# A residual recurrence on one core: its prologue put in another order, with the input product summed in two parts

## The chip, the cores and the metric

The kernel runs on one core of a Trainium2 chip. The metric is the device time of one execution, in microseconds (us), as the median of several runs. TensorE (PE) multiplies, VectorE (DVE) and GpSimd (POOL) do elementwise work, ScalarE (ACT) does the tanh, and SyncE (SP), ACT and POOL issue DMA transfers. Each engine runs its own list of instructions, and semaphores order the lists among one another.

## The reference, cut to what matters

```python
# x: (4, 512, 256)   cond: (4, 256)   weight, Wx, Wh: (256, 256)   b: (256,)
ys  = cond / sqrt(256)
d   = rsqrt(einsum('bi,io->bo', ys*ys, weight*weight) + 1e-8)        # "energy", then "demod"
lin = einsum('bsi,io->bso', x * ys[:, None, :], weight) * d[:, None, :]
x2  = x + lin
xp  = einsum('ntd,dh->nth', x2, Wx) + b                              # "input product"
h   = cond
for t in range(512):
    h = tanh(xp[:, t] + h @ Wh)
    out[:, t] = x2[:, t] + h
```

The recurrence is 512 steps long, one after another, and each step is one product with a 256x256 matrix for four sequences.

## The kernel before

Everything is kept transposed: 256 features are two halves of 128 partitions (`HALVES`), and tokens lie along the columns. Time is cut into 32 blocks of 16 steps. A block of x is 16 tokens of 4 sequences, 64 columns for each half.

**A step.** `recurrence` adds h @ Wh into the PSUM tile `z_all`, which already holds that step's xp. It has 16 calls of `matmul`, each with 32 columns of weights (`by_tiles`, line 216, puts four of them side by side on column tiles of the array). ACT then applies tanh, one half at a time. The profile shows a weight load and a matmul for each pass of a call, and an f32 call takes two passes, so a step is 32 pairs of a load and a matmul. This text counts PE's program in such pairs.

**Work between the steps.** In each step PE gets one more piece of work: a transpose of the next x (step 0), the linear product into `lin_ps` (steps 5 and 6), a transpose of the output (step 7), the input product into `input_ps` (steps 9 and 10), and in the rest 512 columns of zeros into `idle_ps` (`stream_zeros`), whose result nobody reads. DVE makes `xs_t`, `lin_t`, `x2_next`, the sums, and writes `input_ps` plus the bias into `z_all` (`seed`). A middle block has 588 pairs (16 x 32, twice 32 for the products, and 12 others). The last block has 527, since it has no next x.

**How the program is laid out.** `blocks` writes block 0 out, then one loop body for blocks 1 to 30, then block 31 written out. So block 0, the body and block 31 are three separate stretches of code.

**The prologue** is what stands ahead of block 0, and all of the change lies in it. PE's list before is, in order: 16 matmuls of zeros that open `z_all`; 1280 columns of zeros; two small transposes of cond; 1408 columns of zeros; the transpose of the first x (line 211); the energy product (`energy_ps`, which lies in the bank of `input_ps`; line 219); the linear product in four calls on the whole array (`whole_array_piece`, line 228), of which each is two passes; 1536 columns of zeros; the input product, in four such calls; 1024 columns of zeros. That is 78 pairs. DVE makes ys and its square, copies cond into h, squares w0 (line 392), then `take_x` (lines 346 and 347), energy (395), `lin_t` (351), `x2_next` (355), and the four seeds (370). POOL makes the constants, issues the transfer of Wh (195) and computes demod = energy to the power -0.5 (199). ACT issues the transfers of w0 and Wx, and SP those of cond, x, bias and the second x.

Of the kernel before, what the change touches and what calls it, by code (L numbers as in the profile page):

```python
# [7 lines left out]
ALU = mybir.AluOpType  # L8
# [27 lines left out]
def build_cond_residual_rnn(nc, x, cond, w0, wx, wh, bias, out):  # L36
# [14 lines left out]
    with ctx:  # L51
# [134 lines left out]
        @block_ctx.gpsimd  # L186
        def _(pool):
            nc.gpsimd.memset(ident[:], 0.0).then_inc(ident_zeroed, 1)
            nc.gpsimd.memset(minus_half[:], -0.5).then_inc(minus_half_set, 1)
            pool.wait_ge(ident_zeroed, 1)  # L190
            nc.gpsimd.affine_select(out=ident[:], in_=ident[:], compare_op=ALU.not_equal, fill=1.0,
                                    base=0, pattern=[[-1, P]], channel_multiplier=1).then_inc(ident_ready, 1)

            nc.gpsimd.memset(h_t[:, :, 0:PAD + (L - 1) * B], 0.0).then_inc(h_padded, 1)
            pool.dma_start(wh_sb[:], split_rows(wh)).then_inc(wh_loaded, DMA)

            pool.wait_ge(minus_half_set, 1)
            pool.wait_ge(energy_ready, 1)
            nc.gpsimd.tensor_tensor(demod[:], energy[:], minus_half[:], ALU.pow).then_inc(demod_ready, 1)

        @block_ctx.tensor
        def _(pe):
# [24 lines left out]
            def whole_array_piece(dst, weights, tokens, half, k):  # L227
                return nc.tensor.matmul(dst[:, half * N:(half + 1) * N], weights[:, k, half * P:(half + 1) * P],  # L228
                                        tokens[:, k].rearrange("p b t -> p (b t)"),
                                        start=(k == 0), stop=(k == HALVES - 1))  # L230

# [10 lines left out]
            stream_zeros(1280)  # L242
# [7 lines left out]
            stream_zeros(1408)  # L250
            pe.wait_ge(x_first_loaded, HALVES * DMA)
            transpose_x(1)

            pe.wait_ge(ys_sq_ready, 1)
            pe.wait_ge(w0_sq_ready, 1)
# [5 lines left out]

            pe.wait_ge(xs_ready, 1)
            for half, k in PIECES:
                last = whole_array_piece(lin_ps, w0_sb, xs_t, half, k)
            last.then_inc(lin_summed, 1)
            stream_zeros(1536)
            pe.wait_ge(wx_loaded, DMA)
            pe.wait_ge(x2_ready, 1)
            for half, k in PIECES:
                last = whole_array_piece(input_ps, wx_sb, x2_next, half, k)  # L270
            last.then_inc(input_summed, 1)
            pe.wait_ge(wh_loaded, DMA)
            pe.wait_ge(h_padded, 1)
            stream_zeros(1024)
# [59 lines left out]
        def _(dve):  # L334
# [14 lines left out]
            def make_x2(n):  # L349
                dve.wait_ge(lin_summed, n)  # L350
                nc.vector.tensor_tensor(cut(lin_t, 0, L), rows(lin_ps[:, 0:HALVES * N]), per_column(demod), ALU.mult)\  # L351
                    .then_inc(lin_ready, 1)
                dve.wait_ge(lin_ready, n)
                dve.wait_ge(x_t_ready, n)
                nc.vector.tensor_tensor(x2_next[:], lin_t[:], x_t[:], ALU.add).then_inc(x2_ready, 1)  # L355
# [32 lines left out]
            for half in range(HALVES):  # L388
# [3 lines left out]
            nc.vector.tensor_tensor(w0_sq[:], w0_sb[:], w0_sb[:], ALU.mult).then_inc(w0_sq_ready, 1)  # L392
            take_x(1)
            dve.wait_ge(energy_summed, 1)
            nc.vector.tensor_scalar(energy[:].rearrange("p h b -> p (h b)"), energy_ps, EPS, None,
                                    ALU.add).then_inc(energy_ready, 1)
            dve.wait_ge(demod_ready, 1)
            make_x2(1)
            dve.wait_ge(x2_ready, 1)
            keep_x2(0, HL)  # L400
            dve.wait_ge(z_opened, 1)
            dve.wait_ge(input_summed, 1)
            dve.wait_ge(bias_loaded, DMA)
            for parity in range(2):
                seed(parity, 0, HL)
# [40 lines left out]
        def _(act):  # L446
            act.dma_start(w0_sb[:], split_rows(w0)).then_inc(w0_loaded, DMA)
            act.dma_start(wx_sb[:], split_rows(wx)).then_inc(wx_loaded, DMA)

# [37 lines left out]
```

## Time and profile before

| | us |
|---|---|
| median of 3 runs | 385.13 |
| lowest, highest | 384.68, 385.96 |
| the profiled execution, its own time | 385.64 |
| its span, first to last instruction | 383.9 |
| start of block 0's first step in it | 13.33 |

The profiled execution is one more run of the same kernel, 0.51 us above the median. Of its time, 1.74 us lie outside the span. All start times below count from the span's start.

### The profile page before, as it was taken

The numbers are of one execution on the slowest core, as the hardware profiler recorded it, in microseconds if no ns is written. First come the engines' busy times: TensorE is split into PE (matmuls) and PEld (weight loads), VectorE is DVE, ScalarE is ACT, GpSimd is POOL, SyncE is SP. The second block draws the span as 40 slices with busy tenths as digits, with TensorE's granted clock in tenths as the row PEclk, the third lists the DMA queues.
The fourth block names the chain that finished last, engine by engine and source line by source line (L and its number), as shares of the span: only waits on it lengthen the run. The fifth ranks groups of instructions, "written<-read, shape, count | busy, mean of one in ns | idle before, by whom it ended". The sixth has DMA issues, their size and how long they took to land.

```text
span 383.9 us, 41755 instructions
## 1 busy us (share of the span) xinstructions
PE 362.6 (94%) x18834; PEld 244.8 (64%) x18834; DVE 117.2 (31%) x615; ACT 157.9 (41%) x1026; POOL 3.4 (1%) x10
## 2 busy tenths in 40 slices
PE   6987799999999999999999999999999999999974
PEld 3666587666666666666666666666666666666643
DVE  2211232332333332332333332332333332332310
ACT  1122234444444444444444444444444444444431
POOL 3000000000000000000000000000000000000000
PEclk9999999999999999999999999999999999999995
DMA  3000000000000000000000000000000000000000
GB/s 96 10 3 12 12 8 14 14 8 13 14 14 14 7 13 14 14 8 13 14 14 13 7 13 14 14 8 13 14 14 14 7 14 14 13 9 12 7 10 10
DMA packets 9625, 5.23 MB, mean 14 GB/s; under 512 B 837, under 2 KB 9545, under 8 KB 9609
## 3 DMA queue, kind: packets, MB, share of 16 engines
q1 hardware_dynamic: 8984, 4.20, 3.8%
q10 hardware_dynamic: 544, 0.52, 0.4%
q8 instruction: 14, 0.23, 0.2%
q0 software_dynamic: 80, 0.26, 0.2%
q14 instruction: 3, 0.02, 0.0%
HBM read 2.89 MB, written 2.10 MB: 13 GB/s over the span
## 4 chain that ended last, share of the span: by engine, by line
PE 93%; issue 4%; DMA 1%; ACT 0%; SPq 0%; DVE 0%; DVEq 0%
PE z_all L219 59%; PE idle_ps L206 20%; PE lin_ps L219 5%; PE input_ps L219 4%; PE rows_ps L211 2%; PE rows_ps L214 2%; DMA x_rows<-in_x_dram 1%; PE input_ps L228 0%; PE lin_ps L228 0%; ACT h_t L458 0%; SPq L158 0%; SPq L164 0%; DVE sum_t L363 0%; DVE out_rows L376 0%; DVEq L441 0%
## 5 line engine op out<-in xcount | busy, mean ns | idle before, releaser
L219 PEld LDWEIGHTS z_all<-h_t,wh_sb 128*32 128x32 f32 x16384 | 204.8, 115 | 124.6 <-ACT h_t L458 101.7
L219 PE MATMUL z_all<-h_t,wh_sb 128*32 128x4 f32 x16384 | 249.9, 179 | 13.4 <-issue 9.2
L458 ACT ACTIVATE h_t<-z_all 128x4 f32<-128x4 f32 x1024 | 156.4, 174 | 219.7 <-PE z_all L219 217.3
L206 PE MATMUL idle_ps<-zeros 128*32 128x512 bf16 x336 | 134.9, 406 | 0.0
L370 DVE TENSOR_SCALAR z_all<-input_ps,bias_t 128x16 f32<-128x16 f32 x256 | 49.0, 238 | 161.5 <-ACT h_t L458 159.2
L206 PEld LDWEIGHTS idle_ps<-zeros 128*32 128x32 bf16 x336 | 34.5, 104 | 2.4 <-issue 2.1
L351 DVE TENSOR_TENSOR lin_t<-lin_ps,demod 128x128 f32<-128x128 f32 x32 | 9.3, 292 | 77.3 <-PE lin_ps L219 75.5
L219 PE MATMUL lin_ps<-xs_t,w_sb 128*32 128x64 f32 x992 | 27.6, 230 | 0.0
L219 PE MATMUL input_ps<-x_next,wx_sb 128*32 128x64 f32 x992 | 26.9, 229 | 0.0
L363 DVE TENSOR_TENSOR sum_t<-x_now,h_t 128x32 f32<-128x32 f32 x128 | 21.4, 208 | 8.5 <-ACT h_t L458 8.5
L219 PEld LDWEIGHTS lin_ps<-xs_t,w_sb 128*32 128x32 f32 x992 | 18.9, 115 | 0.2
L219 PEld LDWEIGHTS input_ps<-x_next,wx_sb 128*32 128x32 f32 x992 | 18.3, 117 | 0.0
L358 DVE COPY x_now<-x_next 128x64 f32<-128x64 f32 x64 | 12.5, 195 | 4.3
L211 PE MATMUL rows_ps<-ident,x_rows 128*128 128x128 f32 x32 | 11.1, 346 | 2.4 <-DMA x_rows<-in_x_dram 2.4
L214 PE MATMUL rows_ps<-ident,sum_t 128*128 128x128 f32 x32 | 10.9, 342 | 0.8 <-DVE sum_t L363 0.8
L376 DVE COPY out_rows<-rows_ps 128x128 f32<-128x128 f32 x32 | 9.1, 284 | 5.0 <-PE rows_ps L214 5.0
L346 DVE TENSOR_TENSOR xs_t<-rows_ps,ys 128x128 f32<-128x128 f32 x32 | 9.0, 280 | 2.9 <-PE rows_ps L211 2.9
L355 DVE TENSOR_TENSOR x_next<-lin_t,x_t 128x128 f32<-128x128 f32 x32 | 9.3, 292 | 1.1
L347 DVE COPY x_t<-rows_ps 128x128 f32<-128x128 f32 x32 | 9.0, 280 | 0.0
L211 PEld LDWEIGHTS rows_ps<-ident,x_rows 128*128 128x128 f32 x32 | 4.6, 143 | 3.8 <-DMA x_rows<-in_x_dram 3.2
L214 PEld LDWEIGHTS rows_ps<-ident,sum_t 128*128 128x128 f32 x32 | 4.6, 142 | 1.5 <-DVE sum_t L363 0.9
L228 PEld LDWEIGHTS input_ps<-x_next,wx_sb 128*128 128x128 f32 x8 | 1.8, 328 | 0.8 <-issue 0.8
(27 smaller groups left out, 15.0 us busy)
## 6 DMA issues: line engine op xcount, KB each, us to landing
x_rows<-in_x_dram SPq DMA_DIRECT2D x64, 32.0 KB
out_dram<-out_rows SPq DMA_DIRECT2D x64, 32.0 KB
w_sb<-in_L_cond_weight_dram ACTq DMA_DIRECT2D x1, 256.0 KB, 2.7
wx_sb<-in_L_cond_Wx_dram ACTq DMA_DIRECT2D x1, 256.0 KB, 3.0
wh_sb<-in_L_cond_Wh_dram POOLq DMA_DIRECT2D x1, 256.0 KB, 4.6
cond_rows<-in_cond_dram SPq DMA_DIRECT2D x1, 4.0 KB
bias_t<-in_L_cond_b_dram SPq DMA_DIRECT2D x1, 1.0 KB, 4.2
```

Of the source, the lines that this page charges most:

```text
L206: nc.tensor.matmul(idle_ps[0:Q, 0:n], zeros[:, 0:Q], zeros[:, 0:n], start=True, stop=True, tile_position=(0, 0))
L211: nc.tensor.transpose(xt_ps, x_rows[:, slot, :], ident[:]).then_inc(x_transposed, 1)
L214: nc.tensor.transpose(out_ps, sum_t[:].rearrange("p h b t -> p (h b t)"), ident[:]).then_inc(out_transposed, 1)
L219: last = nc.tensor.matmul(dst[Q * q:Q * (q + 1), :], weights[:, at:at + Q], moving, tile_position=(0, Q * q), **flags)
L346: nc.vector.tensor_tensor(cut(xs_t, 0, L), rows(xt_ps), per_column(ys), ALU.mult).then_inc(xs_ready, 1)
L351: nc.vector.tensor_tensor(cut(lin_t, 0, L), rows(lin_ps[:, 0:HALVES * N]), per_column(demod), ALU.mult)\
L355: nc.vector.tensor_tensor(x2_next[:], lin_t[:], x_t[:], ALU.add).then_inc(x2_ready, 1)
L358: nc.vector.tensor_copy(cut(x2_now, lo, hi), cut(x2_next, lo, hi)).then_inc(x2_kept, 1)
L363: last = nc.vector.tensor_tensor(sum_t[:, half, :, lo:hi], x2_now[:, half, :, lo:hi], h, ALU.add)
L370: last = nc.vector.tensor_scalar(dst[:, :, PAD:SLOT], src[:, parity, lo // 2:hi // 2], bias_t[:, half:half + 1], None, ALU.add)
L376: nc.vector.tensor_copy(out_rows[:], out_ps).then_inc(out_rows_ready, 1)
L458: nc.scalar.activation(h_t[:, half, h_at:h_at + B], z_columns(s % 2, half, z_at, z_at + B), ACT.Tanh).then_inc(h_ready[half], 1)
```

## The change

PE computes the energy ahead of the first transpose of x; w0 is squared half on DVE and half on POOL; Wh is fetched over ACT's queue instead of POOL's; both products of the prologue go by column tiles; and the input product is summed in two parts, first Wx times x (as soon as x is there), then Wx times `lin_t`, instead of Wx times their sum. The banks are opened for this by a product of zeros. The zero columns go from 5248 in all to 2304. The seeds are now written ahead of `x2_next` and its copy.

```diff
@@ gpsimd
-            pool.dma_start(wh_sb[:], split_rows(wh)).then_inc(wh_loaded, DMA)
+            pool.wait_ge(w0_loaded, DMA)
+            nc.gpsimd.tensor_tensor(w0_sq[:, 1], w0_sb[:, 1], w0_sb[:, 1], ALU.mult).then_inc(w0_sq_ready, 1)
@@ tensor
-            def whole_array_piece(dst, weights, tokens, half, k):
-                return nc.tensor.matmul(dst[:, half * N:(half + 1) * N], weights[:, k, half * P:(half + 1) * P],
-                                        tokens[:, k].rearrange("p b t -> p (b t)"),
-                                        start=(k == 0), stop=(k == HALVES - 1))
-            stream_zeros(1280)
+            stream_zeros(1024)
...
-            stream_zeros(1408)
-            pe.wait_ge(x_first_loaded, HALVES * DMA)
-            transpose_x(1)
-
+            stream_zeros(512)
             pe.wait_ge(ys_sq_ready, 1)
-            pe.wait_ge(w0_sq_ready, 1)
+            pe.wait_ge(w0_sq_ready, HALVES)
...
             last.then_inc(energy_summed, 1)
-
+            pe.wait_ge(x_first_loaded, HALVES * DMA)
+            transpose_x(1)
+            stream_zeros(256)
+            pe.wait_ge(w0_loaded, DMA)
             pe.wait_ge(xs_ready, 1)
             for half, k in PIECES:
-                last = whole_array_piece(lin_ps, w0_sb, xs_t, half, k)
+                last = piece_of_product(lin_ps, w0_sb, xs_t, half, k)
             last.then_inc(lin_summed, 1)
-            stream_zeros(1536)
+
+
             pe.wait_ge(wx_loaded, DMA)
-            pe.wait_ge(x2_ready, 1)
+            pe.wait_ge(x_t_ready, 1)
+            pe.wait_ge(energy_ready, 1)
+            by_tiles(input_ps[:, 0:HALVES * N], zeros, 0, zeros[:, 0:HALVES * N], start=True, stop=True)
             for half, k in PIECES:
-                last = whole_array_piece(input_ps, wx_sb, x2_next, half, k)
+                by_tiles(input_ps[:, half * N:(half + 1) * N], wx_sb[:, k], half,
+                         x_t[:, k].rearrange("p b t -> p (b t)"), start=False, stop=True, skip_group_check=True)
+            stream_zeros(256)
+            for k in range(HALVES):
+                pe.wait_ge(lin_ready, k + 1)
+                for half in range(HALVES):
+                    last = by_tiles(input_ps[:, half * N:(half + 1) * N], wx_sb[:, k], half,
+                                    lin_t[:, k].rearrange("p b t -> p (b t)"), start=False, stop=True,
+                                    skip_group_check=True)
             last.then_inc(input_summed, 1)
+            stream_zeros(256)
             pe.wait_ge(wh_loaded, DMA)
             pe.wait_ge(h_padded, 1)
-            stream_zeros(1024)
@@ vector
-            nc.vector.tensor_tensor(w0_sq[:], w0_sb[:], w0_sb[:], ALU.mult).then_inc(w0_sq_ready, 1)
-            take_x(1)
+            nc.vector.tensor_tensor(w0_sq[:, 0], w0_sb[:, 0], w0_sb[:, 0], ALU.mult).then_inc(w0_sq_ready, 1)
             dve.wait_ge(energy_summed, 1)
...
+            take_x(1)
+            dve.wait_ge(lin_summed, 1)
             dve.wait_ge(demod_ready, 1)
-            make_x2(1)
+            for half in range(HALVES):
+                factor = demod[:, half].rearrange("p (b o) -> p b o", o=1).broadcast_to([P, B, L])
+                nc.vector.tensor_tensor(lin_t[:, half], rows(lin_ps[:, half * N:(half + 1) * N]), factor, ALU.mult)\
+                    .then_inc(lin_ready, 1)
+            dve.wait_ge(z_opened, 1)
+            dve.wait_ge(bias_loaded, DMA)
+            dve.wait_ge(input_summed, 1)
+            for parity in range(2):
+                seed(parity, 0, HL)
+            dve.wait_ge(lin_ready, HALVES)
+            dve.wait_ge(x_t_ready, 1)
+            nc.vector.tensor_tensor(x2_next[:], lin_t[:], x_t[:], ALU.add).then_inc(x2_ready, 1)
             dve.wait_ge(x2_ready, 1)
             keep_x2(0, HL)
-            dve.wait_ge(z_opened, 1)
-            dve.wait_ge(input_summed, 1)
-            dve.wait_ge(bias_loaded, DMA)
-            for parity in range(2):
-                seed(parity, 0, HL)
@@ scalar
             act.dma_start(wx_sb[:], split_rows(wx)).then_inc(wx_loaded, DMA)
+            act.dma_start(wh_sb[:], split_rows(wh)).then_inc(wh_loaded, DMA)
```

PE's prologue is 157 pairs long after the change: 16 that open `z_all`, 6 of zero columns, 2 for cond, 32 for the energy, 1 for x, 32 for the linear product, 4 that open the bank, and 32 for each part of the input product.

## Rows read from the trace of the kernel before

**Rows 1.** The page: the granted clock in 40 slices of the span.
```profile
PEclk9999999999999999999999999999999999999995
```

**Rows 2.** The chain that ended last, first 20 us: start, length, what.
```profile
1.92 4.61 DMA x_rows<-in_x_dram
```

**Rows 3.** Timeline of the prologue: start, length, engine, line, what [idle before <-releaser].
```profile
3.46 0.69 DVE L392 TENSOR_TENSOR w_sq<-w_sb 128x512 f32<-128x512 f32 x1
6.58 0.47 PE L211 MATMUL rows_ps<-ident,x_rows 128*128 128x128 f32 x1 [2.43 <-DMA x_rows<-in_x_dram]
6.98 0.61 PE L219 MATMUL input_ps<-ys_sq,w_sq 128*32 128x4 f32 x32
...
7.52 1.97 PE L228 MATMUL lin_ps<-xs_t,w_sb 128*128 128x64 f32 x8
...
7.99 1.68 POOL L199 TENSOR_TENSOR demod<-energy,minus_half 128x8 f32<-128x8 f32 x1 [5.40 <-DVE energy L395]
...
9.70 0.29 DVE L351 TENSOR_TENSOR lin_t<-lin_ps,demod 128x128 f32<-128x128 f32 x1 [1.87 <-POOL demod L199]
...
10.82 1.97 PE L228 MATMUL input_ps<-x_next,wx_sb 128*128 128x64 f32 x8
...
12.88 0.67 DVE L370 TENSOR_SCALAR z_all<-input_ps,bias_t 128x16 f32<-128x16 f32 x4 [2.34 <-PE input_ps L228]
...
13.33 0.80 PE L219 MATMUL z_all<-h_t,wh_sb 128*32 128x4 f32 x32
```

**Rows 4.** Timeline of block 0, steps 5 to 7 and 10.
```profile
18.18 0.45 PEld L219 LDWEIGHTS lin_ps<-xs_t,w_sb 128*32 128x32 f32 x16
18.23 0.64 PE L219 MATMUL lin_ps<-xs_t,w_sb 128*32 128x64 f32 x16
...
20.54 0.50 PE L219 MATMUL z_all<-h_t,wh_sb 128*32 128x4 f32 x24 [0.76 <-issue]
...
24.00 0.32 PE L219 MATMUL z_all<-h_t,wh_sb 128*32 128x4 f32 x9 [0.57 <-issue]
```

**Rows 5.** Waits: engine, line, waited for: us in total, times, longest.
```profile
PE z_all L219 <- issue: 9.2, 11, 1.6
```

**Rows 6.** DMA queues in 18.05 to 18.10 and 21.65 to 21.70: packets, MB, share.
```profile
q8 instruction: 1, 0.02, 130.6%
...
q8 instruction: 1, 0.02, 115.1%
```

**Rows 7.** DMA queues in 3.0 to 3.2 and 4.5 to 5.0.
```profile
q10 hardware_dynamic: 67, 0.07, 95.7%
...
q1 hardware_dynamic: 185, 0.03, 35.0%
```

**Rows 8.** The issue of Wh's transfer: bytes, us from issue to landing.
```profile
wh_sb<-in_L_cond_Wh_dram POOLq DMA_DIRECT2D x1, 256.0 KB, 4.6
```

**Rows 9.** Groups by shape, first 16 us: POOL's widest operation.
```profile
L191 POOL TENSOR_SCALAR_AFFINE_SELECT ident<-ident 128x128 f32<-128x128 f32 x1 | 0.3, 291 | 0.2 <-POOL ident L188 0.2
```

**Rows 10.** Busy time by stage: stretch, its length, engines' busy us, granted clock, DMA share.
```profile
19.78:48.50 28.72, 22.25 (x908) 17.76 (x907) 5.47 (x28) 7.70 (x49) 0.00 (x0) 1.00 0.03 9
48.50:62.00 13.50, 13.50 (x589) 10.84 (x588) 3.65 (x19) 5.01 (x32) 0.00 (x0) 1.00 0.03 10
62.00:364.50 302.50, 298.49 (x16465) 197.34 (x16464) 100.94 (x532) 136.34 (x897) 0.00 (x0) 1.00 0.04 12
...
372.00:383.90 11.90, 6.15 (x231) 4.42 (x231) 0.63 (x3) 2.34 (x15) 0.00 (x0) 0.53 0.05 14
```

**Rows 11.** The zero columns, 512 a call, in 48.5 to 61.9 and 62.5 to 364: busy us, mean ns.
```profile
L206 PE MATMUL idle_ps<-zeros 128*32 128x512 bf16 x11 | 6.4, 577 | 0.0
...
L206 PE MATMUL idle_ps<-zeros 128*32 128x512 bf16 x279 | 105.0, 376 | 0.0
```

**Rows 12.** Timeline of the last block: two pauses of PE.
```profile
370.31 0.17 PE L219 MATMUL z_all<-h_t,wh_sb 128*32 128x4 f32 x1 [1.21 <-issue]
...
378.05 0.29 PE L219 MATMUL z_all<-h_t,wh_sb 128*32 128x4 f32 x9 [0.60 <-issue]
```

More of the change, by code:

```diff
@@ L352, in make_x2 @@
                     .then_inc(lin_ready, 1)
-                dve.wait_ge(lin_ready, n)
+                dve.wait_ge(lin_ready, n + 1)
                 dve.wait_ge(x_t_ready, n)
```

## The prediction

> **What bounds the kernel now.** I read the chain of waits first. In its first 20 us it starts with one wait for the first x, whose data land at 6.53 us [rows 2], and from there on it is PE's own list nearly without a gap. The timeline of the prologue shows what that list is [rows 3]: transpose at 6.58, energy at 6.98, eight whole-array passes of the linear product in 1.97 us, zero columns until `x2_next` is there, eight passes of the input product in 1.97 us, seeds at 12.88, first step at 13.33. So from the landing of x to the first step there are 6.8 us, and each part of them moves the end one for one, since 512 steps stand in a row behind it. `lin_t` waits 1.87 us at 9.70 for demod, which POOL began at 7.99 and needed 1.68 us for [rows 3]; the linear product ended at 9.49, so that wait cost only 0.2.
>
> Behind the prologue two more things set the pace. The first is PE's program itself. PE pauses with nothing to wait for: 11 times, 9.2 us [rows 5], as at 20.54 and 24.00 [rows 4]. About 2.5 us ahead of each such restart one packet of 16 KB passes on the queue named instruction (18.05, 21.65) [rows 6]. Counting pairs from the start, the pauses stand at pairs 347, 475 and so on, every 126 or so: 16 KB of program each, called a page here. From the packet times I infer: when PE enters page n, page n+1 is asked for; the packet shows 1.05 us later, and the code can be used 3.5 us after the request. Executing a page at the early pace takes 3.15 us, so in blocks 0 and 1 PE runs at the fetch's pace, about 3.75 us a page (28.72 us between 19.78 and 48.50 hold 22.25 busy ones [rows 10]). The loop body is then present, and the pauses stop until the last block, whose code is new again [rows 12].
>
> The second is PE's clock. A call of 512 zero columns takes 577 ns on average between 48.5 and 61.9, and 376 between 62.5 and 364 [rows 11], although the column of the granted clock shows 1.00 in both [rows 1, 10]. A middle block takes 13.3 us before 62 (588 pairs in 13.5 us), and 302.5/28 = 10.8 us after it [rows 10]. I read this as the 1.2 GHz level until 62 us and 2.4 GHz from there on; near the end the column itself drops to 0.53 [rows 10]. Each block that runs at the low level costs 2.5 us. Ahead of the rise PE had run without a pause since 48.0.
>
> **The change part by part.** Clock times assume x lands at 6.53 as before.
>
> *Energy earlier.* w0 is squared at 3.46 [rows 3]. Half the columns on DVE take half of 0.69, 0.35 us. POOL's half, 256 columns of a two-input product, the trace doesn't show. Nearest rows: POOL's 128-column operation took 0.29 us [rows 9], so 0.58 for 256 is my value; the upper bound is that plus the whole of demod's 1.68, 2.3 us. Energy from its start to demod's start is 7.99 - 6.98 = 1.0 us, demod 1.68. With 0.58: energy starts on PE at 4.1, demod is ready at 6.8. With 2.3: 5.8 and 8.5. `lin_ps` is complete at 8.6 (below), so either way POOL is hidden. If POOL took more than about 2.4 us, the energy would hold back the transpose of x behind it in PE's list, one for one. The Trainium skill (GPSIMD Engine Reference, section 3.1) speaks against this part: elementwise work is about twice as slow there as on VectorE. [...]
>
> The energy's 32 pairs leave the stretch after x. The 256 zero columns in their place run while DVE makes `xs_t`. That was already hidden before: the linear product started at 7.52 because `xs_t` was ready then. So the start stays at 7.52: gain 0. It also takes away the demod wait, which counts below.
>
> *Linear product by column tiles.* Before: 1.97 us from 7.52. After: 32 pairs. In block 0, at the same clock level, 16 such pairs issue in 0.45 us, and the last matmul ends 0.19 later (0.64 for the group) [rows 4]. So it issues until 8.42 and is complete at 8.61.
>
> *Opening the bank, and Wx times x.* Four pairs of 128 bf16 columns side by side, 0.11 us (a quarter of a 512-column call, of which 577 ns [rows 11] include some 150 that the next call overlaps); then 32 pairs, 0.90 us: until 9.43. x_t has long been copied. The 256 zero columns take 0.21: 9.64.
>
> *Wx times lin_t.* DVE has its halves at about 8.86 and 9.1 (a half is under the whole's 0.29 [rows 3]), before PE asks at 9.64. Another 0.90 us, then 0.19 until the last result: 10.73. Before, the input product ended at 10.82 + 1.97 = 12.79. Gain 2.06 us. Bounds: no zero columns wait on anything else, so it can't be more than 0.2 better; if the two products' pairs ran as slowly as the fastest pace of the pages (3.75/126 = 30 ns a pair instead of 28) it is 0.2 worse.
>
> *Seeds first, x2 later.* Seeds to the first step stays 0.09 + 0.45. `x2_next` and its copy now come behind the seeds, 0.5 us of DVE, done about 12.0; DVE's next turn is after step 1 at about 12.4. Hidden; if not, the seeds of steps 2 and 3's far half come later by the overlap, and PE waits for them only from step 2 on.
>
> *Wh over ACT's queue.* POOL loses its issue, ACT gains one of about 0.5 us ahead of its table load, 9 us before its first tanh. Wh needed 4.6 us from its issue [rows 8] and is wanted at about 11: hidden. The open point is x. While q10 (w0 and Wx) moves 67 packets in 0.2 us at 95.7% of the engines, q1 (SP's, with x) moves none, and it gets through only later, 185 packets from 4.5 to 5.0 [rows 7]. Wh now adds 256 KB to q10, some 0.8 us at that rate; but the transfers that POOL's queue had in progress from 3.5 to 5 are gone. I take 0, with bounds of 0.8 us either way, one for one on the end.
>
> *What the longer prologue does to the pages.* The prologue grows from 78 to 157 pairs, 0.63 of a page. The second page is entered at pair 95, which moves from the first step (13.3) back into Wx times x (9.0); its successor is there by 12.6, before it is needed. The third page is entered in step 1 at +1.6 from the first step, so the fourth can be used at +5.1; PE gets there at +5.0. Before, that restart came at +7.2, but 81 pairs further on, which is 2.4 us at the fetch's pace; this balances within 0.4. The seven pages behind it are the same in number, and the loop's second pass starts 35.2 us after the first step as before. I take 0, with -0.6 (the page in which the loop begins was asked for 1.3 us late, and less of that may remain) to +0.4.
>
> In the last block the same shift costs something. Its first new page is entered 25 pairs in instead of 106, so the three restarts come 81 pairs earlier, and 123 pairs remain behind the last one instead of 42. Before, the block took 14.6 us (364.5 to 379.1). After: 0.4 + 3.66 + 3.73 + 4.0 to the third restart (gaps as measured between the requests and restarts, two of which are [rows 12]), then 123 pairs, 3.1 us at the low level: 14.9. Cost 0.3, with bounds of 0 and 0.7 (a fourth page reached just at the end).
>
> The Trainium skill (Runtime: NRT & Kernel Launch, Instruction fetch mechanics) has the 16 KiB pages, but calls their crossing mostly hidden. The trace disagrees by its 9.2 us of pauses. By the rule the 0.3 would be 0 and the sum 0.3 us lower.
>
> **Sum.** -2.06 + 0 + 0.3 = -1.8 us. Against the profiled execution's 385.64 that is 383.9; the median of the runs lies 0.5 lower, so I forecast a median of 383.4.
>
> **Rivals.**
>
> *Forecast (0.50):* 383.4, with its own range of 382.4 to 384.4 from the bounds above.
>
> *The clock rises later by up to a block (0.15):* the pauses and PE's pieces shift against whatever decides on the clock. The four runs of before differ by 1.3 us, half a block at the low level, so such a shift exists. 383.4 + 1.3 to 2.5 = 384.7 to 385.9.
>
> *It rises much later (0.10), the rival with the other sign:* two blocks more at the low level cost 5.0 us: 388.4. It turns to slower when the rise comes about 1.2 blocks later, where 1.2 x 2.5 eats the gain and the 1.2 us of tolerance begins at 1.2 more. For it: the rise came late before too, in block 2, and I have only one profile that shows where. Against it: the narrow spread of the runs.
>
> *It rises earlier (0.12):* half a block to one block, 380.9 to 382.1. More isn't to be had, because up to the end of block 1 the page fetch and not the clock sets the pace. For it: the last pause moves from step 15 of block 1 to step 12. The Trainium skill (TensorE: Matmul & The Clock Gate, Part 1) would have sustained work release the clock, which a fuller prologue might do at once; here PE was busy without a pause from 6.58 to 19.78 and its calls kept their slow length, so the trace disagrees.
>
> *x lands later, behind Wh (0.13):* 0.7 to 2 us lost, 384.1 to 385.4; the change then shows as no difference. For it the empty q1 in [rows 7], against it that x also had to share with POOL's transfers before.
>
> **How the numbers follow.** A measurement of this kernel tells apart about 0.3%, 1.2 us: faster is below 383.97, slower above 386.3. Faster: 0.45 of the forecast's 0.50, the early rise's 0.12, 0.02 of late x, together 0.59. Slower: the much later rise and a little of the one before, 0.12. Same: the remaining 0.29. The range leaves out the far end of the early rise and the much later one: 381.2 to 386.4.
>
> **What would show it.** Right: demod ready before the linear product is complete; linear product complete 1.1 us after its start; first step at 11.3 us; the loop's second pass at about 46.5; three pauses in the last block, the last one with some 123 pairs behind it. Wrong: x landing after 7.2; the transpose of x waiting for the energy; a PE pause in step 0 or 1; zero columns that turn from 577 to 376 ns in another block than block 2.

## The result: faster, by more than forecast

| | before | changed |
|---|---|---|
| median of 4 runs each, us | 384.9 | 379.13 |
| lowest, highest | 383.55, 385.96 | 378.95, 381.16 |
| the profiled execution, own time | 385.64 | 379.06 |
| its span | 383.9 | 377.3 |

The ratio is 0.9882, with a 95% interval of 0.9847 to 0.9918, a gain of 1.2%. The forecast was 383.4, with a range from 381.2: right in sign, but a third of the 5.8 us between the two medians, and 379.13 lies below every case that it named. The changed kernel was measured twice more, each time beside the kernel before: 0.992 (0.9896 to 0.9945) and 0.9898 (0.986 to 0.9937). Its 17 runs have a median of 380.5, and the kernel before has one of 384.1 over 63 runs, in these and all other measurements but the last. So the lasting gain is about 3.6 us, and the first four runs showed the upper part of it. Times and ratios in this document leave out executions that were disturbed on their chip (4 of 12 in e13, 6 of 11 in e14, 4 of 6 in e15, 3 of 12 in e16, 1 of 12 in e9).

**The prologue.** The timeline of the changed kernel (start, length, engine, line, what), which answers to [rows 3]:

```profile
3.46 0.42 DVE L399 TENSOR_TENSOR w_sq<-w_sb 128x256 f32<-128x256 f32 x1 [0.27 <-DMA w_sb<-in_L_cond_weight_dram]
3.51 0.84 POOL L196 TENSOR_TENSOR w_sq<-w_sb 128x256 f32<-128x256 f32 x1 [1.89 <-DMA w_sb<-in_L_cond_weight_dram]
...
4.50 0.61 PE L220 MATMUL input_ps<-ys_sq,w_sq 128*32 128x4 f32 x32 [1.32 <-POOL w_sq L196]
...
5.49 1.66 POOL L200 TENSOR_TENSOR demod<-energy,minus_half 128x8 f32<-128x8 f32 x1 [1.13 <-DVE energy L401]
...
6.14 0.47 PE L212 MATMUL rows_ps<-ident,x_rows 128*128 128x128 f32 x1 [1.02 <-DMA x_rows<-in_x_dram]
...
7.09 1.08 PE L220 MATMUL lin_ps<-xs_t,w_sb 128*32 128x64 f32 x32
...
8.02 1.11 PE L220 MATMUL input_ps<-x_t,wx_sb 128*32 128x64 f32 x32
8.23 0.35 DVE L408 TENSOR_TENSOR lin_t<-lin_ps,demod 128x64 f32<-128x64 f32 x2 [1.09 <-PE lin_ps L220]
...
8.91 1.24 PE L220 MATMUL input_ps<-lin_t,wx_sb 128*32 128x64 f32 x32
...
10.34 0.67 DVE L377 TENSOR_SCALAR z_all<-input_ps,bias_t 128x16 f32<-128x16 f32 x4 [1.75 <-PE input_ps L220]
...
10.98 0.61 PE L220 MATMUL z_all<-h_t,wh_sb 128*32 128x4 f32 x32 [0.62 <-DVE z_all L377]
```

Up to the seeds each step is as forecast. POOL's half of the square takes 0.84 us, longer than the 0.58 of the forecast but hidden; demod is ready at 7.15 while the linear product ends at 8.17, and the product takes 1.08 us. The first step stands at 10.98. From the transpose of x to there it is 4.84 us, against 6.75 before: 1.91 us gained, 2.06 forecast. The 0.15 that are missing lie behind the seeds. From their start to the first step it was 0.45 us, now 0.64: the second of the four seeds ends at 10.72 and PE starts at 10.98, 0.26 later, where it was 13.27 and 13.33 before. The kernels with 1024 zero columns at this place start 0.05 us behind the second seed (before, e11), those with 256 of them 0.26 (changed, e9); no run changes these columns alone. It costs nothing in the end. The kernel before paused for 0.13 us within its first step instead, and from the first seed to the transpose behind step 0 both take 1.18 us (12.88 to 14.06, 10.34 to 11.52). Counted up to that transpose the prologue gained 2.10 us. The other 0.44 us of the 2.35 by which the first step moved are x itself, which lands earlier.

**Where the rest came from.** Stretches of PE's timeline, each from one transpose of x to the next or to the first step, in the profiled executions of this pair and in means over all profiled executions of the two programs (two of before, three of the changed one):

| stretch | before | changed | difference | means |
|---|---|---|---|---|
| span's start to transpose of x | 6.58 | 6.14 | -0.44 | -0.48 |
| to the first step | 6.75 | 4.84 | -1.91 | -1.91 |
| to the transpose in block 0 | 0.73 | 0.54 | -0.19 | -0.29 |
| blocks 0 and 1 | 35.10 | 33.75 | -1.35 | -1.18 |
| block 2 | 13.33 | 11.61 | -1.72 | -0.14 |
| blocks 3 to 29 | 291.58 | 291.31 | -0.27 | -0.39 |
| block 30 to the last transpose | 25.92 | 25.26 | -0.66 | -0.85 |
| sum | | | -6.54 | -5.24 |

"Blocks 0 and 1" runs from block 0's transpose to block 2's. The sum of the means is larger than 3.6 us, because the three profiled executions of the changed kernel (379.06, 378.88, 379.35) are among the fastest of its 17.

Stages of the changed kernel (stretch, length, busy us of the engines, granted clock, DMA share), against [rows 10]:

```profile
44.65:50.10 5.45, 5.45 (x246) 4.35 (x247) 1.59 (x9) 2.00 (x13) 0.00 (x0) 1.00 0.04 12
...
62.00:358.60 296.60, 292.90 (x16171) 193.70 (x16170) 102.19 (x522) 133.67 (x881) 0.00 (x0) 1.00 0.04 12
...
367.00:377.30 10.30, 5.49 (x199) 3.78 (x198) 0.63 (x3) 2.11 (x14) 0.00 (x0) 0.51 0.05 12
```

The zero columns in 44 to 50 and in 50.5 to 358 (busy us, mean ns), against [rows 11]:

```profile
L207 PE MATMUL idle_ps<-zeros 128*32 128x512 bf16 x6 | 3.5, 587 | 0.0
...
L207 PE MATMUL idle_ps<-zeros 128*32 128x512 bf16 x285 | 107.2, 376 | 0.0
```

Nearly the same two lengths as before (577 and 376), but the turn comes at 50.1, in step 6 of block 2, where it came at 61.8, in step 15. Nine steps at 0.67 us instead of 0.83 are 1.4 of the 1.7 us of block 2.

The pauses of the last block, against [rows 12]:

```profile
362.20 0.27 PE L220 MATMUL z_all<-h_t,wh_sb 128*32 128x4 f32 x11 [0.41 <-issue]
365.94 0.32 PE L220 MATMUL z_all<-h_t,wh_sb 128*32 128x4 f32 x17 [0.94 <-issue]
369.68 0.44 PE L220 MATMUL z_all<-h_t,wh_sb 128*32 128x4 f32 x19 [0.58 <-issue]
```

There are three, as forecast, with the long remainder behind the last one, and 3.74 us apart, where the forecast had 3.73 and 4.0. But the first restart comes 3.56 us after the block's start (358.64) and not 4.06, and the whole is shorter than before, not longer.

**Blocks 0 and 1, page by page.** The pauses stand at the same pairs of PE's program in all kernels (347, 474, 602 and so on), so PE's time over the same six pages can be compared, from pair 348 to pair 1108. The kernel before needs 3.96 and 3.91 us a page in its two profiled executions, the changed one 3.64, 3.69 and 3.64, and e3, which has the same list on PE, 3.69. The forecast had 3.75 for every page of both kernels. Over six pages the difference is 1.6 us.

### The profile page after: what moved, and what is told of

Read it like the earlier page. It is cut to its first block, busy times and chain, and to the rows that moved or that the text cites. A ratio compares the mean times of both kernels' runs of the same rounds, so it can differ in the third digit from the quotient of the medians.

```text
span 377.3 us, 41946 instructions
## 1 busy us (share of the span) xinstructions
PE 357.4 (95%) x18913; PEld 240.9 (64%) x18913; DVE 120.4 (32%) x616; ACT 157.6 (42%) x1026; POOL 3.4 (1%) x10
## 4 chain that ended last, share of the span: by engine, by line
PE 93%; issue 3%; DMA 1%; ACT 0%; DVE 0%; SPq 0%; DVEq 0%
PE z_all L220 59%; PE idle_ps L207 19%; PE lin_ps L220 5%; PE input_ps L220 5%; PE rows_ps L212 2%; PE rows_ps L215 2%; DMA x_rows<-in_x_dram 1%; ACT h_t L474 0%; SPq L158 0%; DVE z_all L377 0%; SPq L164 0%; DVE sum_t L370 0%; DVE xs_t L353 0%; DVE out_rows L383 0%; DVEq L455 0%
## 5 line engine op out<-in xcount | busy, mean ns | idle before, releaser
L220 PEld LDWEIGHTS z_all<-h_t,wh_sb 128*32 128x32 f32 x16384 | 202.5, 114 | 124.1 <-ACT h_t L474 100.6
L207 PE MATMUL idle_ps<-zeros 128*32 128x512 bf16 x331 | 131.4, 398 | 0.0
L220 PE MATMUL lin_ps<-xs_t,w_sb 128*32 128x64 f32 x1024 | 28.4, 231 | 0.1
L215 PE MATMUL rows_ps<-ident,sum_t 128*128 128x128 f32 x32 | 10.8, 338 | 0.9 <-DVE sum_t L370 0.9
```

Of the source, the lines that this page charges most:

```text
L207: nc.tensor.matmul(idle_ps[0:Q, 0:n], zeros[:, 0:Q], zeros[:, 0:n], start=True, stop=True, tile_position=(0, 0))
L215: nc.tensor.transpose(out_ps, sum_t[:].rearrange("p h b t -> p (h b t)"), ident[:]).then_inc(out_transposed, 1)
L220: last = nc.tensor.matmul(dst[Q * q:Q * (q + 1), :], weights[:, at:at + Q], moving, tile_position=(0, Q * q), **flags)
```

## The experiments

The padding used in several of them is a helper in PE's list, zero products of 4 columns, put where PE is idle anyway:

```python
def pad(pairs):
    for _ in range(pairs):
        nc.tensor.matmul(idle_ps[0:Q, 0:4], zeros[:, 0:Q], zeros[:, 0:4], start=True, stop=True,
                         tile_position=(0, 0))
```

"Place of the head" below is the number of pairs between the last page border and the start of the loop: 67 in the kernel before, and 20 in the changed one (67 + 79 - 126). It is counted from a border every 126 pairs and can be off by a few. A padding ahead of the loop moves the head, the borders within the body, the jump at its end and block 31 by the same number of pairs, so these can't be told apart by it alone. A "warm block" is one of blocks 3 to 29, in which the loop's code is present and the clock is up; its length is their mean.

### Page borders: padding the kernel before and the changed one

```diff
 # before
             stream_zeros(1408)
+            pad(79)
 # changed
             stream_zeros(512)
+            pad(24)
...
+            pad(23)
             pe.wait_ge(x_first_loaded, HALVES * DMA)
```

> The kernel before with 79 more pairs in PE's prologue (zero products of 4 columns), placed where PE idles for x. All else is as before. Pages theory: what came beyond the prologue's own 2.4 us was the place of the 16 KB page borders against the loop's head and the last block; then blocks 0 and 1 together get about 1.4 us shorter, the last block 0.6 us shorter, and the clock may rise earlier in block 2 (1.7 us): 381 to 383 us against 384.9. Rival, the prologue's own work (its order, density and earlier start) made the clock rise earlier: the pads change neither pauses nor rise, within 0.5 us of before.

> The changed kernel with 47 more pairs in PE's two idle gaps ahead of x (24 and 23), so that with the 79 of the change all later code stands exactly one page of 126 pairs further on than before, and the page borders fall in the same steps as before. Pages theory: it loses 1.4 us in blocks 0 and 1, 0.6 in the last block, and perhaps 1.7 by the later rise: 381 to 383 us. Rival: stays at 379.1 within 0.5 us.

The padded kernel before (e1) took 382.9 us, ratio 0.9963 (0.991 to 1.0017); the padded changed kernel (e2) 381.9, ratio 0.9939 (0.9885 to 0.9992), both beside 383.95 for the kernel before. Both times lie in the range of the pages theory, but the stretches don't bear it out. With the padding of 79 blocks 0 and 1 got longer, 35.95, not 1.4 us shorter, and with a whole page more than before (e2) they took 36.3. From block 30's transpose on e1 took 25.09 us, against 25.9 and 25.4 before; but e2, whose borders stand in the same steps as before, took 24.69. So the same places of the borders give neither the same first blocks nor the same last one, and what shortens the last one is open.

### Parts of the change undone

```diff
 # e3: Wh over POOL's queue
+            pool.dma_start(wh_sb[:], split_rows(wh)).then_inc(wh_loaded, DMA)
             pool.wait_ge(w0_loaded, DMA)
...
-            act.dma_start(wh_sb[:], split_rows(wh)).then_inc(wh_loaded, DMA)
 # e4: linear product on the whole array, page borders kept
             stream_zeros(512)
+            pad(24)
...
             for half, k in PIECES:
-                last = piece_of_product(lin_ps, w0_sb, xs_t, half, k)
+                last = whole_array_piece(lin_ps, w0_sb, xs_t, half, k)
```

> The changed kernel with Wh fetched over POOL's queue again, issued ahead of POOL's half of the square. If the third transfer on ACT's queue is what brought x 0.44 us earlier, x lands at about 6.5 again and the median is 0.4 us higher, and POOL's square may start later (the issue takes 0.9 us from 1.7, before w0 lands at 3.4, so no delay). Rival: x's landing is chance; no change.

> The changed kernel with the linear product in four whole-array calls again, and 24 pairs of padding ahead of the energy so that the page borders stay. Forecast: the linear product takes 1.97 us instead of 1.08, first step 0.9 us later, median 0.9 to 1.0 us higher. Rival: hidden (demod or DVE would have been late anyway): under 0.3 us.

e3: 380.4 us, and x is transposed at 5.88, no later than in the changed kernel. So in this one profile it is not the queue of Wh that brings x forward. The transpose of x comes at 5.88 to 6.23 in the eleven profiles with the changed prologue or a form of it, and at 5.78 to 6.59 in the nine of the kernel before and its forms, where one program showed both 5.83 and 6.47 (e15, e18). What brings it forward is open.

e4: from x to the first step 5.86 us instead of 4.84, that is 1.02 more, for the 0.86 more of the product itself:

```profile
7.15 1.94 PE L234 MATMUL lin_ps<-xs_t,w_sb 128*128 128x64 f32 x8
```

So in the prologue this part of the change is worth 1 us, as forecast. Its time was 382.2, ratio 0.9929 (0.9862 to 0.9995), and an interval as wide as that holds the changed kernel's ratios too: the time alone does not show the 1 us.

### Without the clock

```diff
-FILL = 512
+FILL = 64
```

> The kernel before with 64 instead of 512 zero columns between the steps (the same number of instructions). PE's clock should then never leave the low level, in this kernel and in the next, so that their difference holds the prologue and the page borders without the clock. Slower than before by some 60 us.

> The changed kernel with 64 instead of 512 zero columns between the steps. Clock theory (a good part of the 5.8 us is the earlier rise of the clock): the difference to the kernel before with the same zero columns is 2.4 us for the first step, 1.4 in blocks 0 and 1 at most, and 0 to 0.6 in the last block, 3 to 4 us. Rival (the gain has nothing to do with the clock): the full 5.8 us. Forecast of the prediction: 1.8 to 2.3 us.

437.6 against 433.6 us in the mean: 4.0 us. In the two profiled executions, 437.89 and 433.97, the clock never rises (a block takes 12.76 and 12.72 us to the end) and they are 3.9 us apart. In the other three executions of the changed kernel the mean of the recorded granted clock is 0.515, so it was up for a short while, and their times, 433.0 to 433.95, are up to 1 us lower. So a gain of about 4 us does not need the clock. The stretches say where it is here: first step 2.1 us, blocks 3 to 29 0.8 (0.03 a turn, in step 15), block 30 to the last transpose 1.6, and blocks 0 and 1 in the other direction, 0.9, with 3.77 us a page in both kernels. So the total agrees with the pair's, but not the terms: at this clock the changed kernel has no faster pages. Its last pages again cost less, and not 0.3 us more.

### The changed kernel again, and with one page border on the loop's head

```diff
 # e7, e12: the changed kernel as it is
 # e8
-            stream_zeros(1024)
+            stream_zeros(512)
+            pad(21)
...
             stream_zeros(512)
+            pad(48)
...
+            pad(36)
             pe.wait_ge(x_first_loaded, HALVES * DMA)
```

> The changed kernel itself, once more, beside the others of this call. If the clock's rise falls in steps 5 and 6 of block 2 by the change, it does so again, at a median of 379; if it is chance, the profile may show it in steps 11 to 15 and the times spread over 2 us.

> The changed kernel once more on the chip of these three, for comparison with them. Between 379 and 381 us.

> The changed kernel with 103 more pairs in PE's idle gaps, so that the loop's head stands right on a page border. Pages theory: the page in which the loop starts loses at most 0.3 us more than in the changed kernel, blocks 0 and 1 as long as there within 0.5 us, the last block up to 0.5 shorter or longer: within 1 us of the changed kernel. Rival (what the other padded kernels lost, they lost by more instructions, wherever the borders stand): 1.5 to 3 us slower than the changed kernel.

e7: 381.1 us (378.88 to 381.65), e12: 379.75 (379.3 to 382.27). In e7's profile the clock does something that the profiles above had not shown. The timeline of its block 0:

```profile
11.89 0.38 PE L207 MATMUL idle_ps<-zeros 128*32 128x512 bf16 x1
...
13.34 0.38 PE L207 MATMUL idle_ps<-zeros 128*32 128x512 bf16 x1
...
14.13 0.59 PE L207 MATMUL idle_ps<-zeros 128*32 128x512 bf16 x1
```

and its stages with the granted clock, which now does show the fall:

```profile
11.00:13.00 2.00, 1.83 (x99) 1.13 (x98) 1.24 (x8) 0.83 (x6) 0.00 (x0) 1.00 0.00 1
13.00:16.00 3.00, 2.34 (x110) 1.77 (x114) 0.33 (x3) 0.86 (x7) 0.00 (x0) 0.62 0.09 26
16.00:20.00 4.00, 3.13 (x154) 2.67 (x149) 1.07 (x5) 1.10 (x7) 0.00 (x0) 0.50 0.01 4
```

The clock was at 2.4 GHz in the first steps and fell back to 1.2 at 13.7. The second rise came in block 2 again, at 54.7, late in it (12.83 us for that block). e12 and e10 show the same, and so does the kernel before in e16, where the granted clock is 1.00 from 19.4 to 22.8 and 0.50 behind it. So the early rise is not the change's doing, and the place of the rise within block 2 differs between executions of one program (11.61, 12.83, 12.91 us for block 2), and of before too (13.33, 11.85).

e8: 389.0 us, 8 us slower than the changed kernel, ratio 1.0142 (1.0108 to 1.0175), against my "within 1 us". With one call of zero columns less, its padding of 105 comes to 104 pairs, and the head stands at pair 124. Its stages tell where most of it went: 5.2 us in the loop, and 3 us in blocks 0 and 1, which took 36.4. 27 blocks, from block 3's transpose to block 30's, in the kernel before, in the changed one, and in e8:

```profile
62.49:354.07 291.58, 287.79 (x15885) 190.27 (x15876) 97.33 (x513) 131.45 (x864) 0.00 (x0) 1.00 0.04 12
```

```profile
56.88:348.19 291.31, 287.74 (x15884) 190.46 (x15876) 100.57 (x513) 131.38 (x864) 0.00 (x0) 1.00 0.04 12
```

```profile
60.95:357.41 296.46, 292.40 (x15885) 192.77 (x15876) 100.59 (x513) 131.41 (x864) 0.00 (x0) 1.00 0.04 12
```

The loop's code is the same and the clock too, and still each turn takes 0.19 us more. In the timeline it is one place, from the zero columns of step 15 to the transpose of step 0, where the loop jumps back: 0.74 us in the changed kernel, 0.93 here.

### The sum in one part, no gap, and tiles alone

```diff
 # e9: one part (DVE makes x2_next ahead of the seeds)
-            by_tiles(input_ps[:, 0:HALVES * N], zeros, 0, zeros[:, 0:HALVES * N], start=True, stop=True)
...
+            stream_zeros(512)
+            pe.wait_ge(x2_ready, 1)
+            for half, k in PIECES:
+                last = piece_of_product(input_ps, wx_sb, x2_next, half, k)
 # e10: no zero columns between the two parts
-            stream_zeros(256)
             for k in range(HALVES):
                 pe.wait_ge(lin_ready, k + 1)
 # e11: the kernel before with tiles
-                last = whole_array_piece(lin_ps, w0_sb, xs_t, half, k)
+                last = piece_of_product(lin_ps, w0_sb, xs_t, half, k)
...
-                last = whole_array_piece(input_ps, wx_sb, x2_next, half, k)
+                last = piece_of_product(input_ps, wx_sb, x2_next, half, k)
```

> The changed kernel with the input product in one part again, Wx times x2_next by column tiles, 512 zero columns while DVE makes x2_next, and the seeds behind it. Two-part theory of the change: the first part hides work, so undoing it costs up to 0.9 us. Rival, from the trace of the changed kernel: PE is the longest chain there (part one, 256 zero columns, part two end at 10.3), and one part could start at 8.9 and end at 10.0; first step 0.2 to 0.3 us earlier, and 36 pairs fewer in the prologue.

> The changed kernel without the 256 zero columns between the two parts of the input product. lin_t's halves are ready at 8.6, part one ends at 8.8, so nothing waits: first step 0.2 us earlier, time 0.2 us lower. Rival: DVE's halves are late and the zeros hid that: no change.

> The kernel before with both products of the prologue by column tiles and nothing else (48 pairs more). Each product takes 1.08 us instead of 1.97, but lin_t waits for demod until 9.67, so only the input product's 0.9 us counts: first step 0.9 to 1.0 us earlier. By the theory that page borders don't matter for blocks 0 and 1 on the mean, the time is 0.5 to 1.5 us lower. Rival, both count: 1.8 us earlier.

From x to the first step: e9 4.71 us, e10 4.64, e11 5.52, against 4.84 and 6.75. So summing in two parts is 0.13 us worse than in one part. PE is the bound there, and one part has 36 pairs less of work. The gap of 256 zero columns costs its 0.2 us. Tiles alone bring 1.23 us of the 1.91, more than the 0.9 of the input product and less than both.

The times don't follow. e10 took 380.8 (0.991, 0.9875 to 0.9945), and e11 with 1.2 us less of prologue 384.4, the time of before (1.0002, 0.9978 to 1.0026). e9, with the second-shortest prologue of these, took 384.9, slower than before (1.0029, 1.0001 to 1.0057). Their blocks 3 to 29 show most of why, e9 first:

```profile
57.67:351.37 293.70, 289.63 (x15884) 192.03 (x15876) 97.33 (x513) 131.39 (x864) 0.00 (x0) 1.00 0.04 12
```

```profile
59.92:353.87 293.95, 289.59 (x15886) 191.93 (x15877) 97.37 (x513) 132.31 (x864) 0.00 (x0) 1.00 0.04 12
```

2.1 and 2.4 us longer than in the kernel before, with the head at 110 and 115. This is not the whole account: by these stretches e9 would equal the kernel before and e11 be 1.2 us slower, so about 1 us of each time is left open, in opposite directions.

### The head of the loop moved by padding

```diff
 # e13: e9 with padding          # e14: e11 with padding
+            pad(36)              +            pad(31)
 # before, padded: e15 and e18 (48), e17 (56)
+            pad(48)
             pe.wait_ge(x_first_loaded, HALVES * DMA)
```

> The changed kernel with the input product in one part, and 36 pairs of padding in PE's idle gap ahead of x, so that the loop's head lies 20 pairs into a page as in the changed kernel, instead of 110. Loop-head theory: without the padding each turn of the loop lost 0.09 us where the loop jumps back, 2.5 us in all; with it a warm block takes 10.79 us again and the time is 380 to 381, 4 us under the same kernel without padding. Rival (the one-part sum itself is slow): stays at 384 to 385.

> The kernel before with column tiles, and 31 pairs of padding ahead of x, so that the loop's head stands as in the changed kernel. Loop-head theory: warm block 10.79 instead of 10.89, time 381.5 to 382.5, against 384.4 without padding. Rival: no difference from the kernel without padding.

> The kernel before with 48 pairs of padding while PE waits for x: no work is changed, only the loop's head lies 115 pairs into a page instead of 67. Loop-head theory: a warm block takes 10.88 us instead of 10.80, time 2 to 3 us higher, 386 to 387. Rival: under 0.5 us of difference.

> The kernel before with 48 pairs of padding, again, since most of the runs of its first measurement were disturbed. Loop-head theory: warm block 10.87 to 10.89 us, time 385.5 to 387. Rival: within 0.5 us of before.

> The kernel before with 56 pairs of padding while PE waits for x, so that the loop's head lies 123 pairs into a page of 126, as in the slow padded kernel (e8). Loop-head theory: a warm block takes 10.98 us instead of 10.80, which over 28 blocks is 5 us: 389 us. Rival (e8 was slow for another reason): under 386.

> The kernel before itself, for a second profile: warm block 10.80 us, first step at 13.1 to 13.3; the stretch from the last block but one to the last transpose 25.9 us if its length comes from the page borders, 25 if it was chance.

| kernel | head at pair | us of a warm block | time, ratio to before |
|---|---|---|---|
| changed (e7) | 20 | 10.78 | 381.1, 0.992 |
| e10 | 19 | 10.78 | 380.8, 0.991 |
| e13: one part | 20 | 10.80 | 381.1, 0.9937 (0.9903 to 0.997) |
| e14: before with tiles | 20 | 10.80 | 381.7, 0.9928 (0.988 to 0.9975) |
| e1: before, padded | 20 | 10.80 | 382.9, 0.9963 |
| before (and e16, 0.9992) | 67 | 10.80 | 384.1 |
| e2: changed, padded | 67 | 10.80 | 381.9, 0.9939 |
| e9: one part | 110 | 10.88 | 384.9, 1.0029 |
| e11: before with tiles | 115 | 10.89 | 384.4, 1.0002 |
| e18: before, padded | 115 | 10.88 | 385.5, 1.0005 (0.9977 to 1.0032) |
| e8: changed, padded | 124 | 10.98 | 389.0, 1.0142 |
| e17: before, padded | 123 | 11.00 | 389.8, 1.0142 (1.0102 to 1.0182) |

e17 has the work of the kernel before and 56 small products in a wait, and it is 5 us slower. Blocks 3 to 29 of e17:

```profile
61.54:358.46 296.92, 292.87 (x15886) 193.15 (x15877) 97.34 (x513) 131.36 (x864) 0.00 (x0) 1.00 0.04 12
```

and the place where it loses it, the jump back (step 15 into step 0), 0.95 us from the zero columns to the transpose, in e17 and then in the changed kernel, 0.74 us:

```profile
203.52 0.38 PE L206 MATMUL idle_ps<-zeros 128*32 128x512 bf16 x1
203.89 0.64 PE L224 MATMUL z_all<-h_t,wh_sb 128*32 128x4 f32 x32
204.47 0.33 PE L216 MATMUL rows_ps<-ident,x_rows 128*128 128x128 f32 x1
```

```profile
207.19 0.38 PE L207 MATMUL idle_ps<-zeros 128*32 128x512 bf16 x1
207.56 0.43 PE L220 MATMUL z_all<-h_t,wh_sb 128*32 128x4 f32 x32
207.93 0.33 PE L212 MATMUL rows_ps<-ident,x_rows 128*128 128x128 f32 x1
```

In e17 the 32 pairs of step 0 take 0.64 us instead of 0.43. By my count there is a page border 3 pairs after the head. In the warm turns of e17 and e8 PE's starts stand still for about 0.17 us ahead of the 8th pair behind the head; in e11 and e18, where the border is 8 or 9 pairs further on, they begin to fall behind at the 16th. So the loss stands at the first page border behind the jump. With the head at 110 to 115 it comes in nearly every second turn: step 0 takes 0.67 us in one turn and 0.73 to 0.81 in the next. With the head at 20 or 67 step 0 takes 0.67 us in nearly every turn. e13 and e14 bear it out from the other side: 36 and 31 useless pairs make e9 and e11 some 3.5 and 2.8 us faster (0.9937 for 1.0029, 0.9928 for 1.0002), of which blocks 3 to 29 account for 2.1 and 2.4. e18 lost less than I expected, 0.2 us by its ratio and 1.2 at the interval's end, so by its time the rival stands. Yet its warm block is 10.88 as forecast, which is 2.2 us over 27 blocks, and its blocks 0 and 1 and its end are no shorter. What makes up for it in the unprofiled runs is open; the profiled one took 387.16, more than all but one. So the loss at 123 is shown by its time too, twice, and the one at 110 to 115 by the stretches and by e9 and e11 against their padded forms.

e16's profile has 25.36 us from block 30's transpose to the end, 0.56 less than the first profile of before. So a part of that stretch is chance. Four executions of PE's list of the changed kernel (25.26, 24.52, 24.58, and e3's 25.41) have a mean of 24.9, against 25.6 for the two of before.

The warm blocks of the pair itself, 10.80 and 10.79 us, differ in step 10, where the second half of the input product follows, and not at the jump. Steps 10 and 11 of block 15, before and then changed:

```profile
198.51 0.47 PE L219 MATMUL z_all<-h_t,wh_sb 128*32 128x4 f32 x32
...
199.23 0.46 PE L219 MATMUL z_all<-h_t,wh_sb 128*32 128x4 f32 x32
```

```profile
192.74 0.47 PE L220 MATMUL z_all<-h_t,wh_sb 128*32 128x4 f32 x32
...
193.44 0.47 PE L220 MATMUL z_all<-h_t,wh_sb 128*32 128x4 f32 x32
```

Over blocks 3 to 29 step 10 takes 0.724 us on average before and 0.709 in the changed kernel, while step 0 takes 0.668 and 0.667. The place of the head doesn't decide on it: it is 0.709 in e2 with the head at 67, and 0.723 to 0.727 in e1, e13 and e14 with the head at 20. The kernels that sum the prologue's input product in two parts have the shorter step; why is open.

No version beat the changed kernel clearly: e13 and e10 have 0.13 and 0.2 us less of prologue, and their times lie within the noise of it.

## Why the prediction was right in sign and wrong in size

*The prologue (forecast -2.06, measured -1.91 to the first step, -2.10 to the transpose behind it).* Right step by step; e4 confirms the linear product's share, e9 and e10 that PE is the bound in the input product. The 0.19 us by which the first step starts later behind the seeds come back within it. The bound that POOL must stay under 2.4 us was not reached, with 0.84.

*x (0, bounds of 0.8 either way).* -0.44 in this pair, and with Wh back on POOL's queue x was no later (e3, one profile). The rival "x lands later behind Wh" is out.

*Blocks 0 and 1 (0, -0.6 to +0.4).* Failed, with -1.35 in this pair and -1.18 in the mean. My model has a page every 3.75 us in both kernels; measured over six pages it is 3.91 to 3.96 before and 3.64 to 3.69 changed. The executions of the changed kernel's list agree among themselves (33.5 to 34.0 us for both blocks) and so do those of before (35.1, 34.6) and of its padded forms e15, e17, e18 (35.06 to 35.09). But kernels whose borders stand in the same steps differ by 2 us (e1 has 35.95, at 3.96 us a page), and e10, one pair shorter, took 35.0. The distance between borders does not predict the length, and what sets the time of a page is open.

*The last block (+0.3, 0 to 0.7).* Failed in sign: -0.66, in the mean -0.85, and -1.6 at the low clock (e5, e6, from block 30's transpose on). The first packet shows 1.17 us after the block's start (359.81), 0.3 sooner than the 0.4 + 1.05 that I had counted, and the restarts stand at 3.56, 7.30 and 11.04 us where I had 4.06, 7.79 and 11.8. e2 at 24.69, with the borders of before, shows that the shift of the borders need not be what shortened it.

*The jump back.* A term that the forecast didn't have at all. I had taken a warm block as 10.8 us whatever the borders. From pair 67 to 20 it was worth nothing: the 0.3 to 0.4 us of blocks 3 to 29 lie in step 10. So the forecast was lucky here; with a prologue that put the head at pair 110 or 123 the jump would have cost 2 or 5 us (e9, e8).

*The clock.* The rival "rises earlier" did happen in the profile of this pair, at half a block, and is 1.7 us of its 6.5. The other executions show that it is not the change's doing, and e5 and e6 give a gain of 3.9 us without it. The much later rise did not come.

So the step that failed is the one on the pages: "I take 0" for blocks 0 and 1 and "Cost 0.3" for the last block, where the runs show -1.2 and -0.85, plus 0.4 in the warm blocks that the forecast had put at nothing. With the prologue's 1.9, x's 0.5, 0.3 between the first step and its transpose and 0.1 in block 2 that is 5.2 us, the difference of the profiled executions. Of the 17 runs of the changed kernel 7 lie within 0.6 of 379.2 and most others near 381, and no profile fell on one of the latter, so what makes them slower than the profiled ones is open, and with it 1.6 us between 5.2 and 3.6. The Trainium skill (Runtime: NRT & Kernel Launch, Instruction fetch mechanics) calls the crossing of a page mostly hidden. In blocks 0 and 1 and the last block the traces disagree, with pauses of up to 1.6 us before. In the warm turns they agree with the head at 20 or 67, and disagree in e17, where 0.2 us a turn come to 5 us.

## What to carry to other kernels

In a kernel whose engine runs a loop longer than a few pages of its program, compare the length of one warm turn before and after any edit ahead of the loop. If it moved, look at the place where the loop jumps back: if the time is lost there, the edit shifted the loop against the page borders, and a few padding instructions in an idle stretch can be worth as much as the edit (3.5 us for the 36 pairs of e13). If it is lost elsewhere, as the 0.01 us of step 10 in this pair, no padding here changed it. Split a sum into two parts only if the engine that does the extra part is not itself the bound: here it was, and two parts took 0.13 us longer than one. One profile of each kernel can't tell a place where the clock rises from chance; take three.

## What the runs showed of the hardware that was not expected

- The jump back of a loop costs PE nothing visible with its head 20 or 67 pairs behind a border of 16 KB of program (at the low clock of e5, with 67, 0.03 us more a turn than with 20, in step 15). At 110 to 115 it costs 0.07 to 0.09 us a turn on average, nearly all of it in every second turn, and at 123 or 124 of 126 it costs 0.20 in each.
- The packet of a page of new code shows 1.0 to 1.9 us after the restart before it (once 2.4, before, 27.77 to 30.19), and from the packet to the next restart behind a pause it took 2.2 us at the least (21.30 to 23.45 in the changed kernel) and 3.0 at the most (39.01 to 41.97 in e15).
- The granted clock rose to 2.4 GHz in the first steps in several executions and fell to 1.2 again, at 13.7 us in e7, ahead of PE's first pause, and at 17.9 in e12, behind it. Ahead of the first change that it records the column reads 1.00 whatever the calls' lengths say, so the length of a 512-column call (587 or 376 ns) is the better witness.
- POOL's product of two inputs with 256 columns took 0.84 us beside DVE's 0.42 for the same, close to the twofold of the Trainium skill (GPSIMD Engine Reference, section 3.1).
